# The last group's output projection and first feed-forward tile in new engine orders, with a third buffer for parts of y

**Trace summary.** The page is one execution under the profiler, slowest core; times in us unless marked ns, Lnnn a source line. Parts: engine busy times, 40 slices in busy tenths (PEclk is TensorE's granted clock), DMA queues, the critical chain, the costliest instruction groups (busy, mean ns, idle before and its releaser), DMA issues.

```text
span 1785.1 us, 33180 instructions
## 1 busy us (share of the span) xinstructions
PE 1751.3 (98%) x10359; PEld 1477.1 (83%) x10359; DVE 1343.6 (75%) x1619; ACT 1137.4 (64%) x2138; POOL 718.5 (40%) x713
## 2 busy tenths in 40 slices
PE   7999999999999999999999999999999999889998
PEld 6888888888888888888888888888888888678877
DVE  7788868886888778886888688868888688854444
ACT  4788648873888378864887388837885488432221
POOL 1465226531564146512662156414661356232310
PEclk9999999999999999999999999999999999999999
DMA  4233113310232023301331123203330223112201
GB/s 160 109 117 105 38 53 106 123 59 35 91 114 100 6 88 106 123 18 58 115 110 59 35 100 107 99 6 98 113 106 23 72 100 107 38 28 84 80 18 42
DMA packets 58056, 140.43 MB, mean 79 GB/s; under 512 B 7120, under 2 KB 18672, under 8 KB 49840
## 3 DMA queue, kind: packets, MB, share of 16 engines
q1 hardware_dynamic: 58032, 140.13, 23.5%
HBM read 137.49 MB, written 2.62 MB: 78 GB/s over the span
## 4 chain that ended last, share of the span: by engine, by line
PE 88%; DVE 6%; issue 3%; ACT 2%; SPq 0%; DMA 0%; POOL 0%; DVEq 0%; ACTq 0%; POOLq 0%
PE pz L440 8%; PE pz L442 8%; PE pz L441 8%; PE px L440 8%; PE px L442 7%; PE px L441 7%; PE pd L522 6%; PE pd L555 6%; PE pd L556 5%; PE pd L557 5%; PE pw L532 5%; PE pw L511 5%; PE pw L502 3%; PE pd L763 1%; PE pd L764 1%
## 5 line engine op out<-in xcount | busy, mean ns | idle before, releaser
L835 ACT ACTIVATE L<-Ab,a_col 128x128 f32<-128x128 f32 x1024 | 306.9, 388 | 10.0 <-POOL a_col L1545 5.8
L1106 DVE SCALAR_TENSOR_TENSOR u<-px,convx,u 128x1022 f32<-128x1022 f32 (+2 forms) x213 | 272.4, 1279 | 26.0 <-DVE u L1106 9.8
L440 PE MATMUL pz<-hT_hi,wz_hi 128*128 128x512 f32 (+1 forms) x664 | 270.9, 408 | 0.0
L440 PE MATMUL px<-hT_hi,wx_hi 128*128 128x512 f32 (+1 forms) x656 | 263.0, 401 | 2.1 <-DVE hT_lo L1305 1.7
L442 PE MATMUL pz<-hT_hi,wz_lo 128*128 128x512 f32 (+1 forms) x664 | 259.7, 391 | 0.0
L441 PE MATMUL pz<-hT_lo,wz_hi 128*128 128x512 f32 (+1 forms) x664 | 259.5, 391 | 0.0
L442 PE MATMUL px<-hT_hi,wx_lo 128*128 128x512 f32 (+1 forms) x656 | 256.9, 392 | 0.0
L441 PE MATMUL px<-hT_lo,wx_hi 128*128 128x512 f32 (+1 forms) x656 | 256.6, 391 | 0.0
L1142 DVE TENSOR_TENSOR L<-L,G 128x1024 f32<-128x1024 f32 x128 | 166.7, 1341 | 90.1 <-ACT L L847 90.1
L301 POOL TENSOR_TENSOR xsd<-xs,w_st 128x384 f32<-128x384 f32 x126 | 102.1, 831 | 252.6 <-DVE xs L1148 252.6
L555 PE MATMUL pd<-wo_hi,y_hi 128*128 128x512 f32 x496 | 199.2, 402 | 3.3 <-DVE y_lo L1221 3.3
(11 more groups left out here) (196 smaller groups left out, 3645.2 us busy)
## 6 DMA issues: line engine op xcount, KB each, us to landing
Ab<-acum_scr SPq DMA_DIRECT2D x64, 1024.0 KB, 4.6
wx_raw<-in_wpair SPq DMA_DIRECT2D x73, 256.0 KB, 3.0
wz_raw<-in_wpair SPq DMA_DIRECT2D x73, 256.0 KB, 3.1
wo_raw<-in_wo SPq DMA_DIRECT2D x64, 256.0 KB, 2.6
wx_raw<-in_w1T SPq DMA_DIRECT2D x10, 256.0 KB, 2.9
wz_raw<-in_w3T SPq DMA_DIRECT2D x10, 256.0 KB, 2.9
wo_raw<-in_w2T SPq DMA_DIRECT2D x10, 256.0 KB, 3.0
y<-in_hT SPq DMA_DIRECT2D x4, 512.0 KB, 6.8
```

The costliest lines, as they stand in the source:

```text
L440: e.matmul(ps[0:rows, b, :], w_hi[:, k, 0:rows], hT_hi[:, k, t], start=(k == 0), stop=False)
L835: a = e.activation(L[:, h, c, :], Ab[:, h, c * P:(c + 1) * P], ACT.Relu, bias=a_col[:, c, h:h + 1], scale=-1.0)
L1106: e.scalar_tensor_tensor(u3[:, :, back:LEN], ps[:, :, 0:LEN - back], w(TAPS - 1 - back), u3[:, :, back:LEN], ALU.mult, ALU.add).then_inc(s ...
```

**Timings so far.**

| | before |
|---|---|
| median of 3 runs | 1785.1 us (1784.83 to 1785.25) |
| the profiled execution | 1786.94 us, span 1785.1 us |
| TensorE (PE) busy | 1751.3 us, 98% |
| VectorE (DVE) busy | 1343.6 us, 75% |
| ScalarE (ACT) busy | 1137.4 us, 64% |
| GpSimd (POOL) busy | 718.5 us, 40% |
| chain that ended last | PE 88%, DVE 6%, issue 3%, ACT 2% |
| mean granted clock | 0.994 |

**Reference program.**

```python
zxbcdt = hidden_states @ in_proj_w.T                     # gate (8192), x (8192), B, C (1024 each), dt (128)
xBC = silu(causal_conv4(xBC)); dt = softplus(dt + dt_bias)
y = ssd_scan(x * dt, A * dt, B, C) + D * x               # 128 heads of 64, 8 groups
y = y * silu(gate)
yg = y.reshape(b, l, 8, 1024)                            # 8 norm groups
y = (yg * rsqrt(mean(yg * yg, -1) + EPS)) * norm_w
x1 = layernorm(hidden_states + y @ out_proj_w.T)

g = silu(lora(x1, w1, A1, B1)) * lora(x1, w3, A3, B3)    # 512 -> 1376
x2 = layernorm(x1 + lora(g, w2, A2, B2))                 # 1376 -> 512
```

**Patch.** In the last group only:

- `y_hi2` and `y_lo2`, in the memory of `L`, are a third pair of buffers for chunks 2 and 5, so that `y_hi` of chunk c waits for the projection of chunk c - 3.
- The matmul that sums the squares of chunk c - 1 is issued in the middle of the 24 matmuls of chunk c (chunk 0's in the middle of chunk 2, chunk 1's after it, chunk 7's at the end).
- VectorE's `accumulate` is cut into `mean` and `add`, with other work between them, the splits of the low-rank factors come later, and `y_carried` comes ahead of a part of `y_lo`. ScalarE and GpSimd get matching orders.
- GpSimd's last gating of y, which waited for all of `L` times `G` (`gl_ok`), waits for the last state step but one (`rec`) instead.
- `turned` has for each batch its own four PSUM regions: batch 0 in `px` and `pz`, batch 1 in `pd` and `pw`. A chunk is turned whole. Batch 0 is turned between chunks 5 and 7 of the projection and is split before the last chunks are added.
- The first feed-forward tile runs as: `px` of batch 0, turning of chunks 4 to 6, half of `pz` of batch 0, turning of chunk 7, the other half, then `px` and `pz` of batch 1. The low-rank product for the next tile comes before the last step of `px` of batch 1.

```diff
+        third = ExitStack()
+        y_hi2 = sb("y_hi2", [P, TPG, P], F32R, stack=third)
+        y_lo2 = sb("y_lo2", [P, TPG, P], F32R, stack=third)
+        third.close()
...
-        turned = (px[:, :, :].rearrange("p b (c n) -> p (b c) n", n=P), pz[:, :, :].rearrange("p b (c n) -> p (b c) n", n=P),
-                  pd, pw)
+        px4, pz4 = (t[:, :, :].rearrange("p b (c n) -> p b c n", n=P) for t in (px, pz))
+        pd4, pw4 = (t[:, :, :].rearrange("p (b c) n -> p b c n", b=2) for t in (pd, pw))
+        turned = ((px4[:, 0], pz4[:, 0], px4[:, 1], pz4[:, 1]), (pd4[:, 0], pw4[:, 0], pd4[:, 1], pw4[:, 1]))
+
+        def y_third(c):
+            r = c % 3
+            return (y_hi2[:, :, :], y_lo2[:, :, :]) if r == 2 else (y_hi[:, r], y_lo[:, r])
 
...
+            def out_last(q, c):
+
+                r = c % 2
+                hi, lo = y_third(c)
+                if c >= 4:
+                    e.wait_ge(acc_ok, done(q - 1))
+                e.wait_ge(yhi_ok, done(q + 1))
+                e.wait_ge(ylo_ok, done(q + 1))
+                for k in range(TPG):
+                    if k == TPG // 2:
+                        s = 0 if c == 2 else c - 1
+                        if s >= 2:
+                            e.wait_ge(ms_ok, done(q - c + s - 1))
+                        squares(q - c + s, s % 2)
+                    e.matmul(po[:, r, :], hi[:, k, :], wo_hi[:, k, :], start=(k == 0), stop=False)
+                    e.matmul(po[:, r, :], hi[:, k, :], wo_lo[:, k, :], start=False, stop=False)
+                    mm = e.matmul(po[:, r, :], lo[:, k, :], wo_hi[:, k, :], start=False, stop=(k == TPG - 1))
+                mm.then_inc(pe_out, 1)
 
...
-            def turn_h(c, ks):
+            def turn_h(c):
 
                 e.wait_ge(ln_ok, done(c + 1))
+                for k in range(KH):
+                    mm = e.transpose(turned[c // CPB][k][:, c % CPB, :], acc[:, c, k * P:(k + 1) * P], ident)
+                mm.then_inc(m_t, 1)
+
+            def last_chunks(g, n):
+                q0 = g * CH
+                e.wait_ge(wo_hi_ok, done(n + 1))
+                e.wait_ge(wo_lo_ok, done(n + 1))
+                e.wait_ge(y_diag, done(n + 1))
+                for c in range(2):
+                    e.wait_ge(yhi_ok, done(q0 + c + 1))
+                    e.wait_ge(ylo_ok, done(q0 + c + 1))
+                    out_part(c, (TPG - 1,)).then_inc(pe_out, 1)
+                e.wait_ge(e2_off, done(n + 1))
+                e.wait_ge(ms_ok, done(q0))
+                out_last(q0 + 2, 2)
+                squares(q0 + 1, 1)
+                out_last(q0 + 3, 3)
+                e.wait_ge(m_bhi, done(1))
+                e.wait_ge(m_blo, done(1))
+                e.wait_ge(acc_ok, done(q0 + 2))
+                e.wait_ge(z_ok, done(TILES))
+                lora_13(0, merge_ps0[0])
+                lora_2(0, P, merge_ps0[1])
+                out_last(q0 + 4, 4)
                 e.wait_ge(m_m1, done(1))
                 e.wait_ge(m_m3, done(1))
                 e.wait_ge(m_m2, done(1))
-                for k in ks:
-                    mm = e.transpose(turned[k][:, c, :], acc[:, c, k * P:(k + 1) * P], ident)
-                mm.then_inc(m_t, 1)
+                turn_h(0)
+                out_last(q0 + 5, 5)
+                turn_h(1)
+                out_last(q0 + 6, 6)
+                turn_h(2)
+                turn_h(3)
+                out_last(q0 + 7, 7)
+                e.wait_ge(ms_ok, done(q0 + 6))
+                squares(q0 + 7, 1)
 
             def group(g, last):
                 m0, n0 = g * (TPG + 1), g * TPG
...
-                    out_part(0, FIRST[3:])
+                    out_part(0, FIRST[3:4])
                 diag(n)
                 off(n)
                 if last:
+                    out_part(0, FIRST[4:])
...
-            turn_h(CH - 3, (0, 1))
-            turn_h(CH - 2, (0, 1))
-            e.wait_ge(acc_ok, done(GROUPS * CH - 1))
-            e.wait_ge(ms_ok, done(GROUPS * CH - 1))
-            for c in range(CPB):
-                turn_h(c, (2, 3))
-            turn_h(CH - 1, (0, 1))
-            for c in range(CPB, CH):
-                turn_h(c, (2, 3))
 
...
+            def first_ff():
+
+                def turned_wait(b, k):
+                    e.wait_ge(m_xhi, done(b * KH + k + 1))
+                    e.wait_ge(m_xlo, done(b * KH + k + 1))
 
                 def in_h1(b, k):
-                    if first:
-                        turned_wait(b, k)
+                    turned_wait(b, k)
+                    if k == KH - 1:
+                        lora_13(1, merge_ps[0])
+
+                def in_h3(b, k):
+                    if k == 0:
+                        lora_2(1, P, merge_ps[1])
+
+                e.wait_ge(m_hi1, done(1))
+                e.wait_ge(m_lo1, done(1))
+                project(px, wx_hi, wx_lo, steps=STEPS[0:KH], before=turned_wait)
+                e.wait_ge(acc_ok, done(GROUPS * CH))
+                e.wait_ge(ms_ok, done(GROUPS * CH))
+                for c in range(CPB, CH - 1):
+                    turn_h(c)
+                e.wait_ge(m_hi3, done(1))
+                e.wait_ge(m_lo3, done(1))
+                project(pz, wz_hi, wz_lo, steps=STEPS[0:2])
+                turn_h(CH - 1)
+                project(pz, wz_hi, wz_lo, steps=STEPS[2:KH])
+                project(px, wx_hi, wx_lo, steps=STEPS[KH:], before=in_h1).then_inc(m_h1, 1)
+                project(pz, wz_hi, wz_lo, steps=STEPS[KH:], before=in_h3).then_inc(m_h3, 1)
+
...
+            def high_last(q, c):
+                e.wait_ge(pe_out, done(q - 2))
+                e.activation(y_third(c)[0], y[:, :, c * P:(c + 1) * P], ACT.Copy).then_inc(yhi_ok, 1)
+
+            def high_h(b, k):
+                e.wait_ge(m_t, done((b + 1) * CPB))
+                t = slice(b * LEN, (b + 1) * LEN)
+                e.activation(hT_hi[:, k, t].rearrange("p (c n) -> p c n", n=P), turned[b][k], ACT.Copy).then_inc(m_xhi, 1)
...
+            def last_chunks(q):
+                high_last(q + 2, 2)
+                squared(q, 0)
+                high_last(q + 3, 3)
+                squared(q + 1, 1)
+                high_last(q + 4, 4)
+                squared(q + 2, 2)
+                squared(q + 3, 3)
+                high_last(q + 5, 5)
+                normed(0)
+                split_fac(1)
+                squared(q + 4, 4)
+                e.wait_ge(pe_x, done(PAIRS))
+                e.wait_ge(pe_z, done(PAIRS))
+                ff_split_1(0, P)
+                ff_split_3(0, P)
+                high_last(q + 6, 6)
+                normed(1)
+                squared(q + 5, 5)
+                high_last(q + 7, 7)
+                normed(2)
+                normed(3)
+                squared(q + 6, 6)
+                squared(q + 7, 7)
+                for k in range(KH):
+                    high_h(0, k)
+                normed(4)
+                normed(5)
+                normed(6)
+                normed(7)
+                for k in range(KH):
+                    high_h(1, k)
 
             with e.Fori(0, GROUPS - 1) as g:
                 group(g, False)
...
-            for b in range(BATCH):
-                for k in range(KH):
-                    seen = (CPB, CH - 1 + CPB)[k // 2] if b == 0 else (CH + CPB, 2 * CH)[k // 2]
-                    e.wait_ge(m_t, done(seen))
-                    t = slice(b * LEN, (b + 1) * LEN)
-                    e.activation(hT_hi[:, k, t].rearrange("p (c n) -> p c n", n=P), turned[k][:, b * CPB:(b + 1) * CPB, :],
-                                 ACT.Copy).then_inc(m_xhi, 1)
...
-            def accumulate(q, c, ps=po):
+            def mean(q, c):
                 e.wait_ge(pe_var, done(q + 1))
                 e.wait_ge(rstd_ok, done(q))
-
                 e.tensor_scalar(ms[:, c:c + 1], pw[:, c % 2 * CH // 2, 0:1], 1.0 / (TPG * P), 4.0 * EPS, ALU.mult,
                                 ALU.add).then_inc(ms_ok, 1)
+
+            def add(q, c, ps=po):
                 e.wait_ge(pe_out, done(q + 1))
                 e.wait_ge(rstd_ok, done(q + 1))
                 e.scalar_tensor_tensor(acc[:, c, :], ps[:, c % 2, :], rstd[:, c:c + 1], acc[:, c, :], ALU.mult,
                                        ALU.add).then_inc(acc_ok, 1)
+
+            def accumulate(q, c):
+                mean(q, c)
+                add(q, c)
+
+            def low_last(q, c):
+                hi, lo = y_third(c)
+                e.wait_ge(yhi_ok, done(q + 1))
+                e.tensor_tensor(lo, y[:, :, c * P:(c + 1) * P], hi.bitcast(F32), ALU.subtract).then_inc(ylo_ok, 1)
 
 
...
                 y_direct(n)
+                y_carried(n)
                 e.wait_ge(yhi_early, done(g + 2))
                 low_pair(slice(0, 2), slice(5, TPG - 1)).then_inc(ylo_early, 1)
-                y_carried(n)
                 gate_last(n)
                 e.wait_ge(yhi_ok, done(q + 2))
                 low_pair(slice(0, 2), slice(TPG - 1, TPG)).then_inc(ylo_ok, 2)
+                low_last(q + 2, 2)
```

(157 more changed lines are left out.)

**Estimate beforehand.** TensorE was taken to bound the kernel (98% busy), but not in this stretch: 10.3 us of waits plus 5.2 at half clock, 15.5, less 2.5 coming back, gave 13 us; predicted 1772.0 us, within 1768.5 and 1778.0.

**Effect.** The kernel now needs 0.63% less time.

| | before | changed |
|---|---|---|
| median | 1785.12 us (1784.83 to 1785.25, 4 runs) | 1774.11 us (1773.76 to 1774.66, 4 runs) |
| ratio | | 0.9937, 95% interval 0.9925 to 0.9948 |
| the profiled execution | 1786.94 us, span 1785.1 us | 1773.76 us, span 1772.0 us |

The kernel is 11.0 us faster, 0.63%; the forecast was 13.1 us. So the parts are compared from mark to mark: a mark is the start of an instruction on TensorE that all kernels have.

A forecast was written before the change was run, and what follows sets the result against it.

The forecast's parts named there:

- four waits: TensorE waits in the stretch: 3.6 us folded squares, 1.8 y_lo of chunk 2, 3.2 last normed chunk, 1.7 hT_lo; 10.3 in all.
- two stretches at half clock: After the first and second pair of waits TensorE's clock halves, 5 to 6 us each; loss 2.6 apiece, 5.2 together.
- the 3.6 us wait: TensorE's wait for folded squares; squares amid a later chunk end it, and with it most likely the half clock.
- the 0.73 us that VectorE idles for each rstd: VectorE's idle time for each rstd, 0.73 us, which cutting accumulate was to fill.
- px and pz of batch 0: At the end, px (12 matmuls, about 2.3 us), then pz, lie over the last addition, norm and split, which were bare.
- 2.5 us come back: Additions into acc hold chunks 4 and 5 about 1 us; last addition 1.3 us late, last turn a few tenths.
- The way to be slower: VectorE waits for means amid chunks, TensorE for y_lo; four waits, half clock: 25 us replace 15.5, 1794 us; slower 0.02.
- the 1.8 us wait for y_lo of chunk 2: TensorE's wait, ended by making y_hi and y_lo of chunk 2 before chunk 0 has left its buffer; 1.8 us.

**Why the prediction was right, and its gain 2 us too large.**

The kernel became 11.0 us faster (1785.1 to 1774.1 us, ratio 0.9937). The main cause is that TensorE has work over two waits of the last group that were bare. The sum of squares of each chunk is taken amid the next chunk's matmuls, and the last addition, norm and turning lie under the first feed-forward matmuls of batch 0. With these two put back together the kernel took 1781.3 us on a chip where before took 1785.6, so that they carry 6.6 of the 11.0 us; alone they cost 2.9 and 3.2 us. The rest is 4.4 us (95% interval 2.1 to 5.7). By the starts of the same TensorE instructions in the traces, most of it lies in the end of the stretch, from the last sum of squares to the second feed-forward tile: with both put back this part still took 18.1 us against 22.5 before. Of that, 12 feed-forward matmuls at full instead of half clock and 8 turning matmuls done earlier account for an estimated 3.3 us, and the waits left there took 3.6 us instead of 5.0. That the clock stayed at full there is seen in one trace of each kernel, so that a part of it may be chance. How much each of the new engine orders gives, among them the cutting of `accumulate`, was not parted. The third buffer counts too: with two buffers the kernel was 3.2 us slower than the changed one; in the new orders it is what keeps the time up to the first sum of squares (17.7 us) from growing to 21.3.

Point by point:

- *TensorE loses 10.3 us to four waits and 5.2 us to two stretches at half clock.* Right. All four waits and both stretches are gone in the trace of the changed kernel, and the stretch from the last tile's states to the second feed-forward tile shrank from 81.1 to 69.2 us, by 11.9. The slow matmuls before ran from 1547.4 to 1553.6 and from 1589.3 to 1595.1 us of the span, about as long as the prediction took them to.
- *Squares amid the next chunk end the 3.6 us wait and its half clock.* Right for the part: the part from the first to the last sum of squares takes 35.5 us instead of 40.9, and 40.7 with the squares put back. What the prediction didn't see is that such a part isn't worth its length: VectorE catches up while TensorE waits, and with the squares put back the part behind became 1.6 us shorter.
- *Cutting accumulate fills the 0.73 us that VectorE idles for each rstd.* Right amid the chunks, where no addition waits for its rstd any more; the last one still waits 1.63 us. What this is worth in time is not shown, since no run put it back.
- *px and pz of batch 0, the first feed-forward matmuls, lie over the last addition and norm.* Right: with all chunks turned ahead of them the end took 3.5 us more, and TensorE waited 3.8 us.
- *2.5 us come back: about 1 us of additions to acc amid the chunks, 1.3 at the last addition, a few tenths at the last turn.* Nearly right: TensorE waited 0.6, 0.8 and 0.2 us there, and 0.5 for the low part of the next weights, 2.1 in all. The way to be slower, several waits amid the chunks with the half clock behind each, didn't come: the one wait there is these 0.6 us.
- *The third buffer ends the 1.8 us wait for y_lo of chunk 2.* This step failed in its size. The wait was gone, and the part up to the first sum of squares took 17.66 us against 17.75: nothing gained. Two orders that the prediction passed over made a new wait of 2.6 us just ahead. GpSimd's gating of tile 6 waits for the last state step but one and holds VectorE for 2.1 us, and `y_carried` goes ahead of the early `y_lo` that TensorE needs; behind the wait TensorE's clock stood at half. With both orders put back the part took 15.97 us, 1.78 less than before, which is the term as it was forecast. Three kernels that kept both orders and whose clock held took 16.8; with the gating alone put back it was 16.45. So of the 1.8 us, 0.8 went to the two orders (0.3 to the gating, 0.5 to `y_carried`, undone in this order) and 0.9 to the half clock, which is in part chance.

Forecast 13.1, less these 1.7, gives 11.4; measured 11.0 by the medians, 11.9 by the traces. The changed kernel with the two orders put back took 1773.7 us, 12.1 below before on its chip; the times alone don't prove that it is faster than the changed one, and the traces show it only for the part up to the first sum of squares.

**What to carry to other kernels.**

A wait that a buffer ends is gained only if what stands ahead of it is no later than before: follow each moved instruction of the diff, the small ones too, to the first place where TensorE needs its output. When an engine's waits are taken out of one part of a chain that another engine paces, some of the gain is given back behind it (here 1.6 of 5.2 us), so price the parts together, not one by one. Work that doesn't depend on the last item (here a whole batch) can cover the last item's latency: here it was worth 3.5 us.

**What the runs showed of the hardware.**

**The same idle time, two clocks.** In five kernels TensorE waited 2.63 us ahead of tiles 5 and 6 of the output projection, with the same work around it. In the changed kernel and in the one with two buffers the granted clock stood at half soon after (1.2 of 2.4 GHz, matmuls 0.43 us apart instead of 0.23); in the three others, those with the squares put back, with all chunks turned first and with both, it stayed at full. First the window behind the wait in the changed kernel, then in the one with all chunks turned first (the granted clock is the number after the five engines):

```profile
1532.00:1536.00 4.00, 4.00 (x15) 3.16 (x14) 2.88 (x6) 2.85 (x4) 0.00 (x0) 0.73 0.02 4
```

```profile
1532.00:1536.00 4.00, 3.85 (x17) 2.89 (x16) 2.91 (x4) 2.26 (x4) 0.00 (x0) 1.00 0.01 3
```

Up to the first sum of squares the difference was 0.9 us (17.66 against 16.8). The Trainium skill, page "TensorE: Matmul & The Clock Gate", section "Part 1: The HAM clock gate", calls the number of slow matmuls at a kernel's start run-variable, as the chip's activity window runs freely. These traces fit that for a wait amid a kernel, though each is of another kernel, so that they don't prove it. The matmuls at 35 us, where every kernel has the same code, show it too. Before, then changed:

```profile
34.97 3.64 PE L489 MATMUL pd<-const,xs 128*128 128x128 f32 x16 [1.11 <-ACT xs L941]
```

```profile
35.08 2.05 PE L498 MATMUL pd<-const,xs 128*128 128x128 f32 x16 [1.11 <-ACT xs L1000]
```

The granted clock from 36 to 40 us was 0.71 before and 1.00 in the changed kernel, and the last tile's states began 1.4 us later before (1522.45 against 1521.03). A span is compared with another only after such a place has been taken out.

**VectorE held by GpSimd.** In the three kernels in which GpSimd's gating runs beside the last state steps (before, and the two with the gating put back), one of these takes 1.7 us instead of 0.43. Before, VectorE (64 such instructions: least, median, most in ns; then two in the timeline):

```profile
L1164 DVE TENSOR_TENSOR S<-S,dec x64: 424/428/1700, 67.2 to 1525.7; 128x256 f32<-128x256 f32 x64
```

```profile
1525.25 0.41 DVE L1171 TENSOR_TENSOR S<-S,pw 128x256 f32<-128x256 f32 x1
1525.70 1.70 DVE L1164 TENSOR_TENSOR S<-S,dec 128x256 f32<-128x256 f32 x1
```

and GpSimd beside them:

```profile
1524.75 2.37 POOL L1565 TENSOR_TENSOR y<-y,yt 128x1024 f32<-128x1024 f32 x1 [3.44 <-DVE L L1142]
```

The step that reads one operand from PSUM (`pw`) ran at its usual length beside GpSimd; the one that reads both from SBUF ended as GpSimd's instruction ended, at 1527.1 to 1527.4. In the changed kernel the same happened to VectorE under the splits `wx_lo` and `wz_lo` on GpSimd (1.41 us for a fold that takes 0.29, 2.31 for a y_lo that takes 1.22), and TensorE's 0.6 us wait for acc comes behind it; that the one makes the other is not shown. The y_lo and the split beside it:

```profile
1556.79 2.31 DVE L1317 TENSOR_TENSOR y_lo<-y,y_hi 128x1024 fp32r<-128x1024 f32 x1
...
1556.68 1.33 POOL L1664 TENSOR_TENSOR wz_lo<-wz_raw,wz_hi 128x512 fp32r<-128x512 f32 x1
```

The Trainium skill, page "SBUF — State Buffer", section "SBUF: two separate sides", says that a VectorE instruction with two SBUF inputs and a GpSimd instruction that reads SBUF exclude each other, and that the one that starts first holds off the other until it ends. The traces agree: before, GpSimd began at 1524.75, and VectorE's step, begun at 1525.70, ended 0.28 us after it. This is what the later gating buys (0.43 us for that step instead of 1.70), and it fits that putting the gating back gained only 0.3 us: TensorE then waited 1.2 us for the state instead.
